# Pacing edge tiles by VectorE's split work, and VectorE's half of a weight split one product step later

### Which function is being tuned?

```python
def _rgcn(x, edge_index, edge_type, weight, root, bias):
    src, dst = (edge_index[0], edge_index[1])
    msgs = x[src]
    out = x @ root + bias
    n = x.shape[0]
    for r in range(weight.shape[0]):
        mask = (edge_type == r).astype(x.dtype)
        sums = jax.ops.segment_sum(msgs * mask[:, None], dst, num_segments=n)
        cnt = jax.ops.segment_sum(mask, dst, num_segments=n)
        mean = sums / jnp.maximum(cnt, 1.0)[:, None]
        out = out + mean @ weight[r]
    return out

u = _rgcn(x, edge_index, edge_type, weight, root, bias)
z = jnp.concatenate([u, x], axis=1) @ w_gate + b_gate
h = jnp.tanh(u) * z + x * (1.0 - z)
...
x = x + _L0_gnn_ref(_layernorm(x, axis=-1), edge_index, edge_type_8, ...)
x = x + _L0_ffn_ref(_layernorm(x, axis=-1)[None], ...)[0]
```

### Which lines change?

steps() now counts an edge tile as one unit and VectorE's part of a chunk split as SPLIT_WORK = 1.1 units. Units come at an even rate over the product steps, 184 + 12 * 1.1 = 197.2 over 304 steps in place of 184 over 304, and each split that has been passed takes 1.1 units away from the edge tiles. VectorE's part of a split has an entry of its own, one product step behind ScalarE's. TensorE's work, and the work of each other engine, is the same in amount.

```diff
             for k in range(3, KC):
                 order += [b[k - 3], a[k]]
             order += b[KC - 3:]
-            half, t, later = NT * KC, 0, {}
+            half, t, splits, later = NT * KC, 0, 0, {}
+            SPLIT_WORK = 1.1
+            paced = ET + 12 * SPLIT_WORK
             for c in range(4 * half):
                 g, (j, k) = c // half, order[c % half]
                 yield "product", g, j, k
 
-                if (c + 1 - LEAD) * ET // (4 * half - LEAD) > t:
+                if (c + 1 - LEAD) * paced / (4 * half - LEAD) - splits * SPLIT_WORK > t + 0.999:
                     yield "edges", t
                     t += 1
                 if j == NT - 1 and k % 2 == 1 and g < 3:
                     later.setdefault(c + LAG_SPLIT, []).append(("split", g + 1, k // 2))
+                    later.setdefault(c + LAG_SPLIT + 1, []).append(("split_low", g + 1, k // 2))
                 if k == KC - 1:
                     later.setdefault(c + LAG_OUT, []).append(("evacuate", g, j))
-                yield from later.pop(c, [])
+                for what in later.pop(c, []):
+                    splits += what[0] == "split_low"
+                    yield what
+            assert t == ET and splits == 12
             for c in sorted(later):
                 yield from later[c]
...
-                    elif what == "split":
+                    elif what == "split_low":
                         split_lo3(*n)
```

### What did one profiled run look like?

One profiled execution on the slowest core, in us unless ns is written; L12 is line 12 of the kernel. 1 busy time (PEld: TensorE's weight loads), 2 busy tenths in 40 slices (PEclk: granted clock), 3 DMA queues, 4 the chain that ended last, 5 costly groups with the idle time before them and its releaser, 6 DMA issues. The chain is left out here.

```text
span 1723.0 us, 21771 instructions
## 1 busy us (share of the span) xinstructions
PE 1654.0 (96%) x7674; PEld 1353.8 (79%) x7674; DVE 1031.2 (60%) x1535; ACT 656.1 (38%) x938; POOL 784.2 (46%) x674
## 2 busy tenths in 40 slices
PE   7999999999999999999999999999999969999997
PEld 5888888888888888888787887877778857777785
DVE  8574656567334342424499999998986775524300
ACT  2311111142221212121266665665564434444453
POOL 1002434676655556555455666655300003645543
PEclk9999999999999999999999999999999989999999
DMA  6229999624435343443799888888865446776754
GB/s 217 92 76 338 305 319 289 222 64 131 145 118 167 111 157 122 129 146 112 245 329 310 291 290 299 288 285 306 273 216 184 157 154 216 216 207 172 175 105 61
DMA packets 182648, 346.26 MB, mean 201 GB/s; under 512 B 25602, under 2 KB 84018, under 8 KB 182544
## 3 DMA queue, kind: packets, MB, share of 16 engines
q1 hardware_dynamic: 92544, 176.38, 30.2%
q0 software_dynamic: 46336, 126.51, 25.2%
q10 hardware_dynamic: 43664, 41.99, 7.5%
HBM read 243.69 MB, written 101.12 MB: 200 GB/s over the span
## 5 line engine op out<-in xcount | busy, mean ns | idle before, releaser
L1824 POOL DMA_INDIRECT gathered<-Y,edges x184 | 232.1, 1262 | 167.6 <-PE banks L2039 139.8
L1789 POOL DMA_INDIRECT SORTED<-edges,place_at x167 | 203.5, 1219 | 181.8 <-DMA SORTED<-edges,place_at 140.5
L935 ACT ACTIVATE ghi<-gathered,edge_w 128x1024 fp32r<-128x1024 f32 x184 | 210.9, 1151 | 137.3 <-DMA gathered<-Y,edges 88.3
L1414 DVE SCALAR_TENSOR_TENSOR glo<-gathered,edge_w,ghi 128x1024 fp32r<-128x1024 f32 x184 | 235.4, 1280 | 27.1 <-ACT ghi L935 26.5
L1800 POOL DMA_INDIRECT edge_w<-INV,edges x184 | 181.0, 984 | 126.5 <-DMA edge_w<-INV,edges 100.9
L1901 PE MATMUL banks<-whi,xhi 128*128 128x512 f32 x480 | 190.4, 397 | 0.6 <-DVE xlo L1253 0.6
L1903 PE MATMUL banks<-whi,xlo 128*128 128x512 f32 x480 | 187.3, 390 | 0.0
L1902 PE MATMUL banks<-wlo,xhi 128*128 128x512 f32 x480 | 187.0, 389 | 0.0
L880 ACT ACTIVATE ring_hi<-raw_chunk 128x512 fp32r<-128x512 f32 x140 | 83.2, 624 | 257.1 <-PE banks L2001 184.5
L2038 PE MATMUL banks<-ghi,sel 128*128 128x512 f32 x368 | 145.7, 396 | 11.5 <-DVE glo L1414 11.1
L1997 PE MATMUL banks<-ring_hi,xhi 128*128 128x512 f32 x400 | 155.7, 389 | 0.0
(11 more groups left out here) (367 smaller groups left out, 3476.6 us busy)
## 6 DMA issues: line engine op xcount, KB each, us to landing
raw<-in_L_ffn_w SPq DMA_DIRECT2D x24, 1024.0 KB, 8.4
t_set<-in_L_gnn_weight ACTq DMA_DIRECT2D x80, 256.0 KB, 4.8
TW<-t_set ACTq DMA_DIRECT2D x80, 256.0 KB, 5.4
raw_chunk<-TW SPq DMA_DIRECT2D x80, 256.0 KB, 2.8
Y<-y_out SPq DMA_DIRECT2D x60, 256.0 KB, 4.2
raw_chunk<-in_L_gnn_weight SPq DMA_DIRECT2D x60, 256.0 KB, 3.0
Y<-half_v SPq DMA_DIRECT2D x50, 256.0 KB, 2.3
w_stage<-in_L_gnn_weight SPq DMA_DIRECT2D x22, 512.0 KB, 4.7
```

Of the source, the lines that this page charges most:

```text
L935: nc.scalar.activation(ghi[:, t % HR], gath[t % GR][:], ACT.Copy, scale=edge_w[:, t:t + 1]).then_inc(g_hi, 1)
L1414: v.scalar_tensor_tensor(glo[t % GR][:], gath[t % GR][:], edge_w[:, t:t + 1], ghi[:, t % HR].bitcast(F32), ALU.mult, ALU.subtract).then_in ...
L1789: nc.gpsimd.indirect_dma_start(out=SORTED, out_offset=bass.IndirectOffsetOnAxis(ap=place_at[:, c:c + 1], axis=0), in_=entry[:, c], in_offs ...
L1824: nc.gpsimd.indirect_dma_start(out=gath[t % GR][:], out_offset=None, in_=Y, in_offset=bass.IndirectOffsetOnAxis(ap=edges[:, t, 0:1], axis= ...
```

### What were the times without the change?

| | |
|---|---|
| median of three runs | 1723.63 us |
| profiled execution, its own time | 1725.1 us |
| its span | 1723.0 us |
| mean granted clock of TensorE, share of full speed | 0.987 |
| TensorE busy | 1654.0 us (96%) |
| VectorE busy | 1031.2 us (60%) |
| ScalarE busy | 656.1 us (38%) |
| GpSimd busy | 784.2 us (46%) |
| first to last product step of the stage, start | 839.4 to 1241.4 us |

### Did it help?

The kernel needs nearly the same time, 0.46% more.

The changed kernel takes 1732.57 us (median of nine runs, 1726.97 to 1738.97) against 1724.62 us of the kernel before in the same comparison (1720.56 to 1732.35): 1.0046 times, 95% interval 1.0027 to 1.0064. It is slower by some 8 us. Ratios and intervals here are of fast runs alone; the one slow run, of the old order without the reload, took 3374.97 us, and without it that kernel's median of 1722.92 us would be 1721.99 us. The profiled execution of the changed kernel is the slowest of its nine (1738.97 us, span 1737.1 us), 6.4 us over their median, so its stops may be longer than those of the usual execution.

A forecast was written before the change was run, and what follows sets the result against it. TensorE was taken as the bound from 841 to 1243 us, except after the three weight switches. The sum was 1723.6 - 7.2 + 2.6 = 1719.0 us, range 1714.0 to 1724.5.

The forecast's parts named there:

- The bound: From 841 to 1243 us TensorE is the bound, except after the three weight switches, where it idles together 7.2 us.
- The gain from balance: At the weight switches 1.1 held-back tiles (1.15 us) pay for a split (about 1.13 us); only 7.2 us can be won.
- the 2.6 us put back: 2.6 us added for VectorE's scant spare time between switches and the later staging buffer release, which makes ScalarE wait longer.
- The rival named for a slower kernel: Between switches gathers or VectorE fall behind; TensorE waits 0.1 us on 140 tiles, 14 us, about 1730 us; slower: 0.08.

### Why was the prediction wrong?

The prediction was 1719.0 us, with a range of 1714.0 to 1724.5 us; the change measured 1732.57 us, outside the range and slower instead of faster.

**The main cause.** The change makes TensorE wait for a turn of the two staging buffers, of which chunks 0 and 2 of a weight half share one and chunks 1 and 3 the other. VectorE's low part of a weight chunk releases a buffer, the reload follows, ScalarE's high part of a later chunk waits for it, and the next edge tile's high part, its low part and TensorE's matmuls stand behind that in the same in-order sequence. From VectorE's part to TensorE's matmul this took 12.6 us at the second of the three switches, from chunk 0 to chunk 2. There the new order puts between the two ends only 7.2 us of TensorE's work, where the old order had 10.6 us, and TensorE stopped for 4.05 us. What shows the cause is a pair of kernels without the reload, in which chunks 2 and 3 are split from the data that chunks 0 and 1 left in the buffers. Without it the changed kernel needed 8.1 us for the same stretch and stopped for 0.20 us there. It took 0.9965 of the kernel before (0.9953 to 0.9977), with it 1.0046 (1.0027 to 1.0064, in a comparison of its own), while the same omission in the old order, side by side with it, changed nothing (0.9995, 0.9984 to 1.0005). That is 0.8 points, some 14 us, for the reload in the new order; from an earlier run of the change without the reload (0.9982) it would be 0.6 points, 11 us.

**The bound was right.** The prediction took TensorE as the bound between the weight switches, where it was busy all of 81 and all of 85 us, with 7.2 us of idle time in the three switches of the kernel before.

**The gain from balance was right in mechanism, and undersized.** The prediction said that VectorE keeps up at the denser rate of edge tiles and that 1.1 held-back tiles pay for a split. With the new pace alone and no reload the three switches held 0.15 us of idle time in place of 6.4 us, and the kernel took 0.9940 of the time before (0.9928 to 0.9953), 10 us less, and 0.9954 (0.9936 to 0.9972), 8 us less, in an earlier comparison; 7.2 us were to be won. What gave the part beyond the idle time was not looked into.

**The step that failed is the 2.6 us put back** for VectorE's thin margin and the later reload. The reload alone cost 11 to 14 us. The prediction named it and ScalarE's 7.0 us of waits for it (with a third load, of root, it was 9.5 us), and gave it the delay of one product step. It left out the edge tiles that the pace holds back. They are TensorE's work too, and they had been covering the reload: at the first switch, on the path from chunk 0, five tiles became two, 2.7 us less, beside two fewer product steps, 1.4 us less. The two halves of the change draw on the same slack. With VectorE's part one step later at the old pace the kernel took 1.0026 of the time before (1.0011 to 1.0042). With the new pace alone it took 1.0000 (0.9986 to 1.0014), its gain just spent on the reload, which costs 8 to 10 us there too. With both it took 1.0046.

**The clock was left out.** The longer stops brought the granted clock down, which no term of the sum held. Around the end of the stop of 4.05 us, from 1048.0 to 1054.8 us, the granted clock was 0.50, the 1.2 GHz level, and matmuls started 0.43 us apart in place of 0.23 us; behind it the clock was 1.00 again. In the stretch 1018 to 1056 us TensorE was idle 1.2 us longer than in the kernel before, but started 137 matmuls in place of 150; the 13 missing ones are 2.9 us at 0.226 us each. In the stretch 915 to 960 us, with a stop of 3.51 us, 26 are missing, 5.9 us, against 3.2 us more of idle time. So the lower clock cost some 4 us in this execution, by an estimate from these counts. It is the slowest of the nine; their mean granted clocks run from 0.981 to 0.989, and the two shortest have 0.987 and 0.989. The Trainium skill, in "TensorE: Matmul & The Clock Gate", Part 1, "What's actually happening", says that the clock gate follows how busy TensorE has been and knows only these two levels; the trace agrees, with 0.50 and 1.00. Before, with stops of at most 1.6 us from 870 to 1243 us, the switches kept a clock of 1.00.

**The rival named for a slower kernel was the wrong one.** It had VectorE or the gathers fall behind at the denser rate between switches, with 1730 us. The time came out near that, but by luck: between the switches TensorE was busy 58.00 of 58 us and 63.53 of 64 us, and the new pace alone lost nothing.

The idle time of TensorE at the three switches goes roughly with the ratio through the profiled kernels; one pair stands the other way (1.0000 and 0.9995), within its intervals. The idle time is of one execution of each kernel; the profiled ones of the last two rows took 4.1 and 6.4 us more than their medians. In the last row but one VectorE's and ScalarE's parts of chunks 2 and 3 stand two product steps further back.

| kernel | idle at the switches | ratio to before |
|---|---|---|
| new pace, no reload | 0.15 us | 0.9940 |
| the change, no reload | 0.3 us | 0.9965 |
| new pace alone | 4.9 us | 1.0000 |
| old order, no reload | 6.4 us | 0.9995 |
| before | 7.2 us | 1 |
| later VectorE part alone | 9.1 us | 1.0026 |
| both, chunks 2 and 3 two steps later | 10.8 us | 1.0042 |
| the change | 12.4 us | 1.0046 |

**What stays open.** The later VectorE part cost 0.25 points even with no reload: 0.9965 against 0.9940, side by side. Their profiled switches idle alike, 0.3 and 0.15 us. The two spans (1715.2 and 1711.3 us) do differ at the start of the edge tiles, 850 to 915 us, by 1.1 us of idle time and a clock of 0.97 against 1.00, but the order of the two kernels is the same up to there, so that is no effect of the later part. An earlier profile of the new pace alone without the reload has the same slow start (clock 0.97) at a span of 1712.8 us, and an earlier one of the change without the reload a start without it at 1712.7 us: with like starts the spans differ by 2.4 and 1.4 us only, where the medians differ by 5.0 us. This cost was measured and not explained. The count of TensorE's work between the ends of the paths orders the kernels only roughly: at the first switch the shorter path of the later part alone has 6.8 us, that of the new pace alone 7.9 us, but the reload cost the first some 5 us at most (1.0026 against 0.9995) and the second 8 to 10 us. No kernel with a third staging buffer was run, which would keep the right weights.

### What carries over to other kernels?

Work that is held back at a busy moment may have been covering a transfer. Before spacing out one engine's work, count for every buffer that turns over there how much work of the bounding engine the order leaves between its release and the first instruction that stands behind its reload, and compare it with the whole chain measured in the trace (here 10.5 to 12.6 us from chunk 0 to chunk 2 in the changed kernel, of which the transfer is a little over half), and not with the transfer alone. Where an engine that works in order waits for a reload, all that stands behind it waits too; the Trainium skill's advice in "DMA: Bandwidth & Descriptors", "Rules for kernel authors", to issue a transfer early and wait for it late, can be followed only if the buffer is released early: here the reload was issued at 1037.76 us, when VectorE had just finished with the buffer.

### What did the runs show of the hardware beyond what was expected?

- A stop of 4.05 us of TensorE cost more than its own length. The granted clock was 0.50 from 1048.0 to 1054.8 us, 1 us before its end to 5.7 us behind it, and 1.00 from then on; at 0.50 matmuls of 512 columns started every 0.43 us (1049.63, 1050.06 us).
- A load of 512 KB into w_stage took 4.6 to 8.1 us from issue to landing in the changed kernel's stage, median 6.3 us, with the DMA engines 0.85 to 0.87 busy between 960 and 1120 us; a reload that is just on time at the lower figure is over 3 us late at the upper.
